# Two attentions in an eight-core kernel: the causal mask by GpSimd behind exp, the fillers and the last projections in other places

## The diff under test

The masks ahead of the second scores go; GpSimd sets what lies above the diagonal to 0 after exp, and the values wait for that. The fillers get other counts and places, and write into the bank of the maxima (TP). Each group is divided by its own sums, and the projections of groups 0 and 1 stand behind the last values.

```diff
-WARM_GROUP = ((4, 1, 1), (3, 0, 0))
-WARM_TAIL = (2, 2, 6)
+WARM_GROUP = (((3, 3), (2, 0), (2, 0)), ((3, 2), (2, 0), (2, 0)))
+WARM_LAST = (1, 1)
+WARM_TAIL = (0, 3)
@@ gpsimd
+            for hd in range(HEADS):
+                pool.wait_ge(*done("a1", "exp", hd + 1))
+                early = pt[:, hd % PT_RING, 0:2 * P].rearrange("p (a q) -> p a q", q=P)
+                pool.affine_select(out=early, in_=early, compare_op=ALU.is_ge, fill=0.0, base=0, pattern=[[0, 2], [1, P]],
+                                   channel_multiplier=-1).then_inc(signal("a1", "cleared"), 1)
@@ vector: the sums
-                dve.wait_ge(*done(ph, "oT", 2))
-                over_sums(slice(0, 2), oT[:, 0:2, :].rearrange("p g s -> p (g s)"))
-                for g in range(2, GROUPS):
-                    dve.wait_ge(*done(ph, "pv", g + 1))
-                    dve.wait_ge(*done(ph, "on", g - 1))
-                    over_sums(slice(g, g + 1), PV[g])
+                for g in range(GROUPS):
+                    src = oT[:, g, :] if g < 2 else PV[g]
+                    if g < 2:
+                        dve.wait_ge(*done(ph, "oT", g + 1))
+                    else:
+                        dve.wait_ge(*done(ph, "pv", g + 1))
+                    if g:
+                        dve.wait_ge(*done(ph, "on", g))
...
@@ tensor: score, scores, values
-                                        start=False, stop=True, skip_group_check=True)
+                                        start=True, stop=True)
...
                     if hd >= 2:
                         pe.wait_ge(*done(ph, "exp", hd - 1))
-                    keep_warm(fill, B_BANKS[hd % 2])
-                    if layer == 1:
-                        mask(B_BANKS[hd % 2], 0, 1)
...
-                        pe.wait_ge(*done(ph, "exp", (g + 1) * PER_GROUP))
+                        pe.wait_ge(*done(ph, ("exp", "cleared")[layer], (g + 1) * PER_GROUP))
...
@@ tensor: project
-                    pe.wait_ge(*done(ph, "on", max(g, 1)))
+                    pe.wait_ge(*done(ph, "on", g + 1))
@@ tensor: order of the groups
-                    scores(4 * g + 2, WARM_GROUP[layer][g])
+                    before, after = WARM_GROUP[layer][g]
+                    keep_warm(before, TP)
+                    scores(4 * g + 2)
+                    keep_warm(after, TP)
...
                 values(2, 0)
+                keep_warm(WARM_LAST[0], TP)
                 scores(14)
                 values(2, 1)
+                keep_warm(WARM_LAST[1], TP)
                 scores(15)
-                last_values(0)
-                last_values(1)
-                keep_warm(WARM_TAIL[0])
+                for j in range(PER_GROUP):
+                    last_values(j)
                 project(0)
                 project(1)
-                last_values(2)
-                last_values(3)
+                keep_warm(WARM_TAIL[0])
+                project(2)
                 keep_warm(WARM_TAIL[1])
-                project(2)
-                keep_warm(WARM_TAIL[2])
                 project(3)
```

More of the change, by code:

```diff
@@ L186, in macaron_kernel @@
         mxs = sb("mxs", [P, 2, T, PER_GROUP, LANE], F32R)
-        turned_sums, inverse = sb("turned_sums", [P, PAIR]), sb("inverse", [P, PAIR // LANE])
+        turned_sums, inverse = sb("turned_sums", [P, SEQ]), sb("inverse", [P, SEQ // LANE])
         wos = sb("wos", [P, 2, GROUPS, P])
@@ L658, in attention @@
                 place_max(GROUPS - 1)
[L660 to L665, removed]
+                for g in range(GROUPS):
[6 more added lines that the diff above has]
+                        dve.wait_ge(*done(ph, "on", g))
+                    link(dve.transpose(turned_sums[:, :], src))
+                    link(dve.reciprocal(inverse[:, :], turned_sums[:, :].rearrange("p (b r) -> p b r", r=LANE)[:, :, HD]))
                     if layer == 0:
-                        link(dve.tensor_scalar(inv, inv, 0.0, None, ALU.max))
-                    link(dve.transpose(turned, inv[:, :, None].broadcast_to([P, n // LANE, LANE])))
-                    to = oT[:, of, :].rearrange("p g s -> p (g s)")
+                        link(dve.tensor_scalar(inverse[:, :], inverse[:, :], 0.0, None, ALU.max))
+                    link(dve.transpose(turned_sums[:, :], inverse[:, :, None].broadcast_to([P, SEQ // LANE, LANE])))
                     if layer == 0:
-                        ins = dve.scalar_tensor_tensor(out=to, in0=src, scalar=-BIG, in1=turned, op0=ALU.max, op1=ALU.mult)
+                        ins = dve.scalar_tensor_tensor(out=oT[:, g, :], in0=src, scalar=-BIG, in1=turned_sums[:, :], op0=ALU.max, op1=ALU.mult)
                     else:
-                        ins = dve.tensor_tensor(to, src, turned, ALU.mult)
+                        ins = dve.tensor_tensor(oT[:, g, :], src, turned_sums[:, :], ALU.mult)
                     ins.then_inc(signal(ph, "on"), 1)
-                dve.wait_ge(*done(ph, "oT", 2))
-                over_sums(slice(0, 2), oT[:, 0:2, :].rearrange("p g s -> p (g s)"))
-                for g in range(2, GROUPS):
-                    dve.wait_ge(*done(ph, "pv", g + 1))
-                    dve.wait_ge(*done(ph, "on", g - 1))
-                    over_sums(slice(g, g + 1), PV[g])
                 dve.wait_ge(*done(ph, "y", 1))
@@ L929, in score, with scores @@
                         ins = pe.matmul(bank[:, at], lanes(ks, hd, kt * P, (kt + 1) * P), lanes(qs, hd, first, SEQ),
-                                        start=False, stop=True, skip_group_check=True)
+                                        start=True, stop=True)
                     return ins
-                def scores(hd, fill=0):
+                def scores(hd):
                     g, j = divmod(hd, PER_GROUP)
@@ L973, in last_values @@
                     hd = HEADS - PER_GROUP + j
-                    pe.wait_ge(*done(ph, "exp", hd + 1))
+                    pe.wait_ge(*done(ph, ("exp", "cleared")[layer], hd + 1))
                     for kt in range(T):
```

## The program it belongs to

```python
x = x + 0.5 * L0_ffn(layernorm(x))          # mixture of experts
x = x + L0_attn(layernorm(x))               # 16 heads of 8, rotary, not causal
x = x + 0.5 * L0_ffn(layernorm(x))
x = x + 0.5 * L1_ffn(layernorm(x))
x = x + L1_attn(layernorm(x))               # 16 heads of 8, causal
x = x + 0.5 * L1_ffn(layernorm(x))
# in both attentions
scores = einsum('bhqd,bhkd->bhqk', q, k) * scale   # L1: + mask, -max above the diagonal
out = softmax(scores) @ v                          # then the heads side by side @ wo + bo
```

## Where the time went without the edit

| | |
|---|---|
| time, 3 runs | 219.94 us median (217.57 to 220.04) |
| profiled execution | 218.6 us, span of core 0: 216.7 us |
| spans of the 8 cores | 216.7, 215.6, 210.0, 216.6, 215.7, 216.2, 214.4, 215.8 us |
| mean granted clock of the 8 cores | 0.921, 0.929, 0.959, 0.921, 0.929, 0.921, 0.936, 0.927 |
| busy on core 0 | TensorE 95%, VectorE 54%, ScalarE 44%, GpSimd 6% |
| granted clock by fortieths (5.4 us) of the span | 9999999999965589999999999999998555999999 |

### One profiled run, no edit

The page is one execution under the profiler, slowest core; times in us unless marked ns, Lnnn a source line. Parts: engine busy times, 40 slices in busy tenths (PEclk is TensorE's granted clock), DMA queues, the critical chain, the costliest instruction groups (busy, mean ns, idle before and its releaser), DMA issues.

```text
span 216.7 us, 3757 instructions; the slowest of 8 cores (210.0 to 216.7 us)
## 1 busy us (share of the span) xinstructions
PE 205.0 (95%) x1438; PEld 154.5 (71%) x1438; DVE 116.3 (54%) x362; ACT 94.7 (44%) x194; POOL 13.3 (6%) x29
## 2 busy tenths in 40 slices
PE   7899999899898998999997899989999999999994
PEld 2599999375443454999994599975655546579994
DVE  3724423878870646234428764666676234575544
ACT  4765775423434513757762433235323434053230
POOL 2008104001000000040000000000100000000000
PEclk9999999999965589999999999999998555999999
DMA  5999998000000000000000000000000000000000
GB/s 106 220 306 268 229 340 270 7 0 3 0 0 0 3 0 0 0 5 0 3 0 0 0 3 2 0 3 2 0 3 0 0 0 3 0 0 3 0 0 26
DMA packets 6465, 9.77 MB, mean 45 GB/s; under 512 B 928, under 2 KB 2864, under 8 KB 6448
## 3 DMA queue, kind: packets, MB, share of 16 engines
q1 hardware_dynamic: 6448, 9.54, 15.6%
HBM read 9.41 MB, written 0.13 MB: 44 GB/s over the span
## 4 chain that ended last, share of the span: by engine, by line
PE 88%; DVE 7%; ACT 2%; DMA 1%; issue 1%; DVEq 0%
PE ps L717 13%; PE ps L793 13%; PE ps L708 8%; PE ps L712 8%; PE ps L709 8%; PE ps L833 7%; PE ps L954 7%; PE ps L929 4%; PE ps L926 4%; PE ps L890 3%; PE ps L987 2%; PE ps L919 2%; PE ps L885 1%; DVE mx L653 1%; DMA x<-in_x 1%; PE ps L738 1%
## 5 line engine op out<-in xcount | busy, mean ns | idle before, releaser
L717 PE MATMUL ps<-idle 128*128 128x512 bf16 x170 | 45.3, 401 | 6.8 <-DVE x L564 2.3
L708 PE MATMUL ps<-xh,wh 128*128 128x256 f32 x138 | 42.5, 308 | 0.0
L709 PE MATMUL ps<-xh,wl 128*128 128x256 f32 x138 | 38.9, 282 | 0.0
L712 PE MATMUL ps<-xl,wh 128*128 128x256 f32 x138 | 38.9, 282 | 0.0
L717 PEld LDWEIGHTS ps<-idle 128*128 128x128 bf16 x170 | 15.8, 100 | 25.4 <-issue 4.0
L382 ACT ACTIVATE arena<-ps,cols 128x256 f32<-128x256 f32 x64 | 26.5, 469 | 15.2 <-PE ps L712 14.9
L793 PE MATMUL ps<-wd,arena 128*128 128x128 f32 x256 | 33.0, 274 | 0.0
L434 ACT ACTIVATE arena<-ps 128x512 f32<-128x512 f32 (+1 forms) x32 | 17.2, 544 | 33.2 <-PE ps L929 18.3
L793 PEld LDWEIGHTS ps<-wd,arena 128*128 128x128 f32 x256 | 30.9, 191 | 0.0
L708 PEld LDWEIGHTS ps<-xh,wh 128*128 128x128 f32 x138 | 26.3, 191 | 0.1
L709 PEld LDWEIGHTS ps<-xh,wl 128*128 128x128 f32 x138 | 26.4, 191 | 0.0
(11 more groups left out here) (118 smaller groups left out, 231.6 us busy)
## 6 DMA issues: line engine op xcount, KB each, us to landing
up_raw<-in_w SPq DMA_DIRECT2D x3, 768.0 KB, 9.0
wd<-in_w SPq DMA_DIRECT2D x8, 256.0 KB, 7.6
up_raw<-in_w SPq DMA_DIRECT2D x7, 256.0 KB, 7.3
wd<-in_w SPq DMA_DIRECT2D x3, 384.0 KB, 9.0
aw<-in_attention SPq DMA_DIRECT2D x1, 640.0 KB, 13.3
rows<-in_rows SPq DMA_DIRECT2D x1, 384.0 KB, 11.5
up_raw<-in_w SPq DMA_DIRECT2D x1, 320.0 KB, 4.4
rope<-in_rope SPq DMA_DIRECT2D x1, 256.0 KB, 13.7
```

The lines of the kernel that those rows point to most:

```text
L708: pe.matmul(dst, whi, src_h, start=start, stop=False)
L709: pe.matmul(dst, wlo, src_h, start=False, stop=False)
L712: return pe.matmul(dst, whi, src_l, start=False, stop=stop)
L717: pe.matmul(ps[:, bank, :], idle[:, 0:P], idle[:, :], start=True, stop=True)
```

## A guess before measuring

TensorE at halved clock was taken to bound both attentions. Clock as before: -4.5 +3.4 +2.5 +0.5 -4, about -2, or 218 us; weighed with clock-kept cases near 212 and 206 us, the forecast was 214.8 us, range 208 to 219.5.

## Measured

The kernel now needs 8.2% less time.

The kernel takes 201.59 us (median of 4 runs, 201.28 to 204.02) against 219.99 us before (217.57 to 220.32): a ratio of 0.918, 95% interval 0.906 to 0.930. The forecast was 214.8 us, range 208 to 219.5.

A forecast was written before the change was run, and what follows sets the result against it.

The forecast's parts named there:

- Where TensorE's clock was said to be the bound: Both attentions: TensorE busy without a gap at halved clock; in the second, core 2 at full clock ends at 210.0 us, core 0 at 216.7.
- The weighing: Both attentions: the cases where cores keep the full clock, near 212 or 206 us, were weighed with half of the chance.
- with the clock as before: Whole kernel, clock still falling: -4.5 +3.4 +2.5 +0.5 -4 = about -2, or 218 us.
- the far end: Whole kernel: if all cores keep the clock in the first attention as well as the second, near 206 us.
- The gap: Between the scores: fillers ahead of the wait for exp fill the gap in which the clock fell; near 212 or 206 us.
- The price of the fillers: Between the scores, about 0.43 us each at half clock: 8 more in the second attention 3.4 us, 6 in the first 2.5.
- The masks and the tail: Second attention: 16 masks removed, about 4.5 us; both tails: projections moved, 3 fillers replace 10, 2 us saved for each attention.
- The select: GpSimd after exp: 256 columns estimated at 0.6 us, beside TensorE; only behind the last exp may it cost 0.5 us.
- the case that came true: Both attentions: all cores keep the full clock, whole kernel near 206 us.
- The way to slower: Scores without masks are thin 32-row work; clock falls, returns some 6 us later, 3 us per attention: 223 us; slower chance 0.08.

## Looking back

### Why the prediction was wrong

**The main cause.** The kernel went from 219.99 to 201.59 us because TensorE keeps its full clock of 2.4 GHz through both attentions, where before it fell to the granted 0.50 (1.2 GHz), and it keeps it because of the new fillers between the scores. With these alone put into the kernel before, 29 of 32 cores had a mean clock of 0.97 or more; without them 75 of 112 cores lay below that. With the old fillers put back into the kernel after, the clock fell again and the time was 210.19 us; with no fillers there all eight cores of the profiled execution fell in the first attention, six in the second, and it took 210.4 us.

Of the 18.1 us that core 0's span lost, about 13.1 are the clock. In the second attention the core that had kept its clock before took 35.81 us, core 0 42.69: 6.88 us. In the first no profiled core kept it before; its length at full clock is put together as 34.50 us (new tail, old fillers, on a core that did not fall) plus 1.53 us (the tail put back alone), so that the fall cost 42.28 - 36.03 = 6.25 us. A count that does not use these stages agrees: 216.7 - 13.1 gives 203.6 us for the kernel before at full clock, and in other executions of that kernel the 15 cores with a mean clock of 1.00 had spans of 202.7 to 203.9 us.

The other 5.0 us are work: the masks 3.11 us, the two tails 1.53 and 1.72 us, less the fillers' own time, which is +1.58 us in the second attention and -0.19 us in the first. These steps lead from one kernel to the next and add up to 18.10 us by construction. The two stages between the attentions are as long in all eight kernels (36.85 and 26.06 us), so lengths from different chips can be joined.

**Where TensorE's clock was said to be the bound, right.** I read that TensorE is busy without a gap at half the clock and that a core with the full clock is 6.7 us quicker. The runs bear it out. At 0.50 the busy time of four microseconds was 4.00 with 26 matmuls; at 1.00 it was 3.84 with 35 before the change, and 3.96 with 44 after it, where the masks are gone.

**The weighing, wrong.** This is the step that failed: "with the clock as before" got half of the chance and a time of 218 us, the clock kept everywhere 206 us only as the far end. It was the far end that happened: in four executions no core's mean clock was below 0.983, and the time was 201.59 us. The row that could have told is the spread: core 2 of the kernel before had kept its clock with 3 fillers in the second attention, so the stage stood at the edge, and with 11 fillers, and the masks and the old tail gone, every core was over it. In the first attention, where all eight cores fell with 6 fillers, 12 were enough as well.

**The gap, wrong in the second attention.** I wrote that the new fillers stand ahead of the wait for exp and fill the gap in which the clock fell. In the second attention of core 0 there was no such gap: TensorE was busy for all of the window before the fall and all of that in which it fell.
```profile
162.00:166.00 4.00, 4.00 (x31) 2.54 (x34) 2.50 (x7) 1.96 (x4) 0.00 (x0) 1.00 0.00 0
166.00:170.00 4.00, 4.00 (x30) 1.93 (x29) 1.65 (x3) 0.98 (x2) 0.00 (x0) 0.57 0.00 0
```
(Kernel before, core 0: window and its length, then busy us of TensorE, its weight loads, VectorE, ScalarE and GpSimd; the granted clock stands third from the end.) In the first attention TensorE did stand idle a little ahead of the fall (3.40 us busy of the four from 54 to 58), so there the gap stays possible. What the runs show is that more fillers between the scores keep the clock, not that they do so by filling a gap.

**The price of the fillers, mis-sized.** I charged 3.4 and 2.5 us, at 0.43 us each, since TensorE had no idle time. That is their price at half the clock, which they do away with. At full clock the 8 more of the second attention cost 1.58 us, nearly all of their own time (a filler takes about 0.21 us there, from 0.39 us for one and 1.46 us for six in a row), so TensorE is the bound there at full clock too. The 6 more of the first cost nothing (-0.19 us), so they stand where TensorE would have waited. Together that is 1.4 instead of 5.9 us. The time given for the case that came true, 206 us, was too high chiefly for this term; the gains from the masks and the tail, given too large, made up for part of it.

**The masks and the tail, a little too large.** I gave 4.5 us for the masks, at 0.32 us each at half clock; with the masks put back alone the kernel took 206.74 us, and they cost 3.11 us, 0.19 us each at full clock. I gave 4 us for the two tails; measured were 2.8 us with the tail put back alone (205.76 us), 3.25 us where the masks stood too.

**GpSimd, right in kind.** The select took 0.41 us, estimated at 0.6, and held up TensorE once, for 0.21 us of the 0.5 that I allowed.

**The way to slower, wrong.** Without the masks the scores were to be thin work on 32 rows that lets the clock fall anyway. With the new fillers and tail no core of eight fell in four executions, neither with the masks nor without them. Without the masks the clock fell again only where the fillers were also fewer, gone or moved behind the wait: with no fillers between the scores all 40 cores of five executions had a mean clock below 0.97.

**What stays open.** The kernel before with the new fillers alone took 215.6 us, where the kernel before on that chip took 217.99: 3 of 32 cores still fell, and the one that was profiled took 10.1 us more in the second attention, while the kernels with also the new tail, or also without masks, showed none in 32 each. So the fillers keep the clock on most cores, and it is not shown what the masks and the tail add to that on the last few. Whether the masks and the old tail only together bring a core to the edge, or this is chance in few executions, was not settled. Whether the bank into which the fillers write matters by itself was not tried: the kernel with as many fillers behind the wait for exp (208.55 us, 8 of 32 cores below a clock of 0.97) changed place and bank together. And in the second attention it is not shown what in the old mix of matmuls lets the clock fall while TensorE is busy.

### What to carry to other kernels

Read the granted clock core by core before pricing anything on TensorE. Where some cores keep it and others fall in the same stage, the stage stands at an edge, and the time of the chip is that of the slowest core: a few more wide matmuls between the scores (14 here, 1.4 us in all) are worth far more than they cost (13.1 us). Price a change at both clocks, and never charge fillers at the half clock that they are there to prevent. Put them ahead of the wait, where the engine may stand idle, rather than behind it: as many behind the wait for exp made the two attentions 1.07 and 0.59 us longer at full clock.

### What the runs showed of the hardware that was not expected

The clock fell while TensorE's busy time was full: on core 5 of the kernel with the new fillers alone the window in which it fell, and the one before, show no idle time (busy time by engine; the clock stands third from the end).
```profile
154.00:158.00 4.00, 4.00 (x25) 2.39 (x23) 2.21 (x3) 1.34 (x3) 0.00 (x0) 1.00 0.01 4
158.00:162.00 4.00, 4.00 (x24) 1.84 (x23) 1.56 (x6) 1.11 (x3) 0.00 (x0) 0.63 0.00 0
162.00:166.00 4.00, 4.00 (x23) 2.11 (x21) 1.96 (x6) 0.79 (x2) 0.00 (x0) 0.50 0.00 0
```
The busy column is thus no sign that a stage is safe; in the 5 us ahead of the fall half or more of the matmuls are on 32 rows (the scores) or to 32 columns (the values), 16 of 32 here and 25 of 38 on core 0 of the kernel before. Whether that is what lets the clock fall was not tried. The same kernel also falls on other cores from execution to execution: the kernel before had cores at 1.00 (202.7 us) and cores at 0.921 (216 us). The Trainium skill (TensorE: Matmul & The Clock Gate, Part 1: The HAM clock gate) says that the throttled state is the gate's default and that activity lifts it, and that one and the same kernel had 6, 11 or 14 slow matmuls, by the gate's phase at its start. The traces agree in that added matmuls end the falls (75 of 112 cores before, none of 32 after) and that the falls change core from run to run; that the phase decides which core falls is not shown here, and the profile's busy time is no measure of that activity, as it was full when the clock fell.

A fall in one core of eight costs the chip nearly as much as a fall in all of them. An execution of the kernel before with three cores below a mean clock of 0.97 took 218.61 us, the profiled one, with all eight below it, 218.6 us. With the new fillers alone seven cores had spans of 204.5 to 208.7 us, one had 214.6 us, and the time was 216.47 us. A fall with more fillers was not a smaller one: it cost core 5 of that kernel 10.1 us in the second attention, with the clock at 0.50 for some 24 us, while core 0 lost 6.88 us in the kernel before and 5.5 us in the kernel after without fillers, each with some 17 us at 0.50. Why the clock stayed down longer there is not shown.
